# A graph block's node pass with the feed-forward done for two tiles at a time

## What was changed

The feed-forward is done for pairs of tiles. One step does `ffn_up` for both tiles (moving operand 250 columns wide instead of 125), the next does `ffn_down` for both. Each is cut in two parts, one ahead of group 4 of the step and one between groups 4 and 5. Before, groups 4 and 5 stood next to each other, between up and down. The step without feed-forward is 24 instead of 10 and 18, and the first half is in step 3. A second bank holds the result of the odd tile. Two tiles and part of a third are left after the pass, as before three tiles. The scratch of the selection moves to other addresses. ScalarE instead of GpSimd clears part of the sums; VectorE's last low parts of the table come ahead of the splitting of the bias; the output leaves in 7 chunks instead of 12.

```diff
-LATER = (10, 18)
-TURNED = 4
+LATER = (24,)
-FINAL_CHUNKS = ((0, 1), (15, 16), (1, 3), (16, 18), (3, 6), (18, 20), (6, 9), (20, 22), (9, 12), (22, 24), (12, 15), (24, 25))
+FINAL_CHUNKS = ((0, 2), (15, 17), (2, 6), (17, 21), (6, 11), (21, 25), (11, 15))
...
+        def ffn_half(t):
+
+            r = t - 3 - sum(k < t for k in LATER)
             return r if r >= 0 and t not in LATER else None
...
-            pool.memset(planes[:, 5:2 * RELS, 0:LOW], 0.0).then_inc(acc_cleared, 1)
...
+                if i == 0:
+                    clear(planes[:, 5:2 * RELS, 0:LOW]).then_inc(acc_cleared, 1)
...
+            def gelu(j, quarter):
+                n = pair_width(j)
+                act.wait_ge(hid_done, 4 * j + quarter + 1)
+                wait_past(act, y_done, 2 * j)
+                for k in range(2):
+                    c = 2 * quarter + k
+                    last = act.activation(hT[:, c, 0:n], bank[4 + quarter % 2][:, k * n:(k + 1) * n], ACT.Gelu_apprx_tanh,
                                           bias=fb1[:, c:c + 1])
                 last.then_inc(gelu2_done, 1)
...
-            take_bias()
             invert_deviation(7)
             normalize(7)
+            take_bias()
+            low_parts(23, 25)
             split_bias()
-            low_parts(23, 25)
...
+            def ffn_up(j, quarter):
+                n = pair_width(j)
+                if quarter == 0:
+                    pe.wait_ge(xt3_done, min(2 * j + 2, TILES))
+                    wait_past(pe, y_kept, 2 * j)
+                wait_past(pe, gelu2_done, 4 * j + quarter - 1)
+                for k in range(2):
+                    c = 2 * quarter + k
+                    for h in range(2):
+                        last = pe.matmul(bank[4 + quarter % 2][:, k * n:(k + 1) * n], w1[:, h, c * P:(c + 1) * P],
+                                         xt3[j % 2][:, h, 0:n], start=h == 0, stop=h == 1)
+                last.then_inc(hid_done, 1)
+
+            def ffn_down(f, half, counted):
+
+                y, j, at = y_bank(f), f // 2, f % 2 * TOK
+                pe.wait_ge(gelu2_done, 4 * j + (4 if f % 2 or half else 2))
...
                 for c in range(4 * half, 4 * half + 4):
-                    last = pe.matmul(y, hT[:, c, :], w2[:, c, :], start=False, stop=c == HCHUNKS - 1)
+                    last = pe.matmul(y, hT[:, c, at:at + TOK], w2[:, c, :], start=False, stop=c == HCHUNKS - 1)
...
+            def ffn_part(t, part):
+
+                half = ffn_half(t)
+                if half is None:
+                    return
+                if half % 2 == 0:
+                    ffn_up(half // 2, 2 * part)
+                    ffn_up(half // 2, 2 * part + 1)
+                else:
+                    ffn_down(half - 1 + part, 0, t)
+                    ffn_down(half - 1 + part, 1, t)
...
                 agg_at(3)
-                if f is not None:
-                    ffn_up(f, 0)
-                    ffn_up(f, 1)
+                ffn_part(t, 0)
                 agg_at(4)
+                ffn_part(t, 1)
                 agg_at(5)
-                if f is not None:
-                    ffn_down(f, 0, t)
-                    ffn_down(f, 1, t)
```

More of the change, by code:

```diff
@@ L36 @@
 CAP_NODE = 1060
-LATER = (10, 18)
-TURNED = 4
+LATER = (24,)
+SELECT = 2512
 NODES = WIN // RELS
@@ L264, in gps_block @@
         inverse = work[:TOK, 4562:4566]
-        hT = work[:, 1500:2500].rearrange("p (c n) -> p c n", c=HCHUNKS)
+        hT = work[:, 512:2512].rearrange("p (c n) -> p c n", c=HCHUNKS)
         n_xt = work[:, 2512:2762].rearrange("p (h n) -> p h n", h=2)
@@ L271, in gps_block @@
         xn2 = work[:, 3786:4042]
-        xt3 = [ctmp[:, 250 * k:250 * k + 250].rearrange("p (h n) -> p h n", h=2) for k in range(TURNED)]
+        xt3 = [ctmp[:, 500 * k:500 * k + 500].rearrange("p (h n) -> p h n", h=2) for k in range(2)]
         junk = work[:, 4292:4548]
@@ L358, in node_groups, with tiles_down, pair_width, y_bank @@
             return range(first_group(t), first_group(t + 1)) if 0 < t < TILES else range(0)
-        def ffn_tile(t):
-            r = t - 2 - sum(k < t for k in LATER)
+        def ffn_half(t):
+            r = t - 3 - sum(k < t for k in LATER)
             return r if r >= 0 and t not in LATER else None
-        def ffn_before(t):
-            return sum(ffn_tile(k) is not None for k in range(t))
+        def tiles_down(t):
+            return sum(2 for k in range(t) if ffn_half(k) is not None and ffn_half(k) % 2)
+        def pair_width(j):
+            return min(2, TILES - 2 * j) * TOK
+        def y_bank(f):
+            return bank[(6, 4)[f % 2]][:TOK, 0:C]
         def wait_normalized(eng, i):
@@ L736, in take_turned @@
                 act.wait_ge(turned2, r + 1)
[L737 to L746, removed]
+                wait_past(act, hid_done, 4 * (r // 2 - 1))
+                act.activation(xt3[r // 2 % 2][:, :, r % 2 * TOK:(r % 2 + 1) * TOK],
+                               bank[3][:, 0:2 * TOK].rearrange("p (h n) -> p h n", h=2), ACT.Copy).then_inc(xt3_done, 1)
+            def gelu(j, quarter):
[5 more added lines that the diff above has]
+                    last = act.activation(hT[:, c, 0:n], bank[4 + quarter % 2][:, k * n:(k + 1) * n], ACT.Gelu_apprx_tanh,
                                           bias=fb1[:, c:c + 1])
@@ L751, in keep @@
                 act.wait_ge(y_done, f + 1)
-                act.activation(kept(Tile(None, f), 0), bank[6][:TOK, 0:C].rearrange("p (r n) -> p r n", r=RELS), ACT.Copy)\
+                act.activation(kept(Tile(None, f), 0), y_bank(f).rearrange("p (r n) -> p r n", r=RELS), ACT.Copy)\
                    .then_inc(y_kept, 1)
             def node_step(t):
-                s, r, f = t - 1, t - 2, ffn_tile(t)
+                s, r, half = t - 1, t - 2, ffn_half(t)
                 if 0 <= s:
@@ L770, in node_step @@
                        .then_inc(tanh_done, 1)
-                if f is not None:
-                    gelu(f, 0)
-                    gelu(f, 1)
+                if half is not None and half % 2 == 0:
+                    for quarter in range(4):
+                        gelu(half // 2, quarter)
+                if half is not None and half % 2 == 1:
+                    keep(half - 1)
+                    keep(half)
                 if t < TILES:
@@ L783, in node_step @@
                     last.then_inc(count_ready, 1)
-                if f is not None:
-                    keep(f)
             for t in range(TILES + 1):
                 node_step(t)
+            for quarter in range(4):
+                gelu(11, quarter)
             take_turned(TILES - 1)
[L790 to L793, removed]
+            keep(22)
+            keep(23)
+            for quarter in range(4):
+                gelu(12, quarter)
+            keep(24)
             act.wait_ge(weights_chosen, 1)
@@ L798, in _ @@
                 y = kept(Tile(None, i), 0)
-                act.activation(y, y, ACT.Copy, scale=work[:TOK, i:i + 1]).then_inc(y_weighed, 1)
+                act.activation(y, y, ACT.Copy, scale=work[:TOK, SELECT + i:SELECT + i + 1]).then_inc(y_weighed, 1)
         @block.vector
@@ L1269, in field @@
             def field(at, n):
-                return work[:T, at:at + n]
+                return work[:T, SELECT + at:SELECT + at + n]
             w, sign, hi_i, lo_i, hi, lo = (field(32 * k, S) for k in range(6))
@@ L1285, in _ @@
             steps_row = field(1100, 60).rearrange("p (d o) -> p d o", d=4)
-            cmp = work[:T, 300:300 + 15 * S].rearrange("p (d s) -> p d s", d=15)
+            cmp = field(300, 15 * S).rearrange("p (d s) -> p d s", d=15)
             low = field(700, S)
-            steps_of_one = field(1240, 60).rearrange("p (d o) -> p d o", d=4)
+            steps_of_one = field(1040, 60).rearrange("p (d o) -> p d o", d=4)
             for d in range(4):
@@ L1328, in _ @@
             dve.memset(equal[:, S:S + 1], 0.0)
-            a, b = sums = [work[:T, 860 + 64 * k:860 + 64 * k + 64] for k in range(2)]
+            a, b = sums = [field(860 + 64 * k, 64) for k in range(2)]
             for s_ in sums:
@@ L1601, in ffn_up @@
                     for h in range(2):
-                        last = pe.matmul(bank[4 + half][:, k * TOK:(k + 1) * TOK], w1[:, h, c * P:(c + 1) * P],
-                                         xt3[f % TURNED][:, h, :], start=h == 0, stop=h == 1)
+                        last = pe.matmul(bank[4 + quarter % 2][:, k * n:(k + 1) * n], w1[:, h, c * P:(c + 1) * P],
+                                         xt3[j % 2][:, h, 0:n], start=h == 0, stop=h == 1)
                 last.then_inc(hid_done, 1)
@@ L1606, in ffn_down @@
             def ffn_down(f, half, counted):
-                y = bank[6][:TOK, 0:C]
-                pe.wait_ge(gelu2_done, f * 2 + half + 1)
+                y, j, at = y_bank(f), f // 2, f % 2 * TOK
+                pe.wait_ge(gelu2_done, 4 * j + (4 if f % 2 or half else 2))
                 if half == 0:
```

(40 more changed lines are left out.)

## The computation

```python
xn = _layernorm(x)
h  = gnn(xn)                    # per relation: sum over edges, / count, @ rel_weight[r]; plus root term, gate
x  = x + h + mix(xn)            # linear attention with 8 heads and a small feed-forward
z  = _layernorm(x)
weights = z @ wr + br           # routing: top 1562 of 3125, the last one dropped
y  = gelu(z @ w1 + b1) @ w2 + b2        # w1 256x1024, w2 1024x256
out = x + z + where(selected, y * weights, 0)
```

## Where the time went without the edit

| what | value |
|---|---|
| median of three runs | 610.29 us |
| the profiled execution, its span | 609.06 us, 607.3 us |
| TensorE busy | 543.5 us, 89% |
| VectorE busy | 472.2 us, 78% |
| GpSimd busy | 416.8 us, 69% |
| ScalarE busy | 253.2 us, 42% |
| chain that ended last | PE 73%, DVE 14%, issue 4%, DMA 3% |
| TensorE busy from 275 to 555 us | 271.24 of 280 us, granted clock 0.99 |
| GpSimd gather, L541 | 392, 963 ns each |

### Profiler output for the unedited kernel

One profiled execution on the slowest core, in us unless ns is written; L12 is line 12 of the kernel. 1 busy time (PEld: TensorE's weight loads), 2 busy tenths in 40 slices (PEclk: granted clock), 3 DMA queues, 4 the chain that ended last, 5 costly groups with the idle time before them and its releaser, 6 DMA issues.

```text
span 607.3 us, 14518 instructions
## 1 busy us (share of the span) xinstructions
PE 543.5 (89%) x4515; PEld 469.2 (77%) x4516; DVE 472.2 (78%) x1885; ACT 253.2 (42%) x689; POOL 416.8 (69%) x452
## 2 busy tenths in 40 slices
PE   3448999979999989999999899999997999999980
PEld 3435666658999878899899788999996899999870
DVE  5976988866576588877878887788888788887766
ACT  4833543325766424343343333333332334344331
POOL 8657777776777777777777777777777777760005
PEclk9658999987999989999999999999998999999995
DMA  9537679782555644444444444444444444440007
GB/s 239 166 110 198 185 201 265 212 275 87 158 154 166 188 131 131 130 130 128 132 129 132 129 138 129 141 134 131 137 131 131 132 131 131 131 129 20 2 3 209
DMA packets 58905, 87.11 MB, mean 143 GB/s; under 512 B 13502, under 2 KB 45773, under 8 KB 58830
## 3 DMA queue, kind: packets, MB, share of 16 engines
q0 software_dynamic: 18816, 51.41, 30.6%
q1 hardware_dynamic: 39067, 33.39, 18.7%
q10 hardware_dynamic: 946, 1.39, 0.8%
HBM read 70.14 MB, written 16.00 MB: 142 GB/s over the span
## 4 chain that ended last, share of the span: by engine, by line
PE 73%; DVE 14%; issue 4%; DMA 3%; ACT 2%; DVEq 2%; POOL 1%; SPq 1%; POOLq 0%
PE bank L1602 15%; PE bank L1615 13%; PE bank L1583 12%; PE bank L1387 9%; PE bank L1451 4%; PE bank L1525 3%; PE bank L1535 3%; PE bank L1573 3%; PE bank L1391 2%; PE bank L1365 2%; PE bank L1459 2%; DVE node_w L1352 2%; DMA acc<-in_x 1%; DMA rows<-table,src_t 1%; POOL rows L541 1%
## 5 line engine op out<-in xcount | busy, mean ns | idle before, releaser
L541 POOL DMA_INDIRECT rows<-table,src_t x392 | 377.7, 963 | 128.3 <-issue 100.9
L1387 PEld LDWEIGHTS bank<-onehot,rows 128*128 128x128 f16 x1568 | 86.9, 99 | 40.7 <-issue 32.4
L1387 PE MATMUL bank<-onehot,rows 128*128 128x96 f16 x1568 | 98.5, 207 | 16.0 <-issue 5.4
L972 DVE TENSOR_TENSOR acc<-bank,acc 128x192 f32 x196 | 69.1, 353 | 48.1 <-PE bank L1391 43.8
L1583 PE MATMUL bank<-node_w,acc 128*125 128x256 f32 x400 | 98.0, 389 | 0.0
L1602 PE MATMUL bank<-ctmp,node_w 128*128 128x125 f32 x800 | 95.7, 277 | 0.2
L1602 PEld LDWEIGHTS bank<-ctmp,node_w 128*128 128x128 f32 x800 | 91.4, 192 | 1.3 <-ACT ctmp L738 0.9
L1615 PE MATMUL bank<-node_w,work 128*125 128x256 f32 x400 | 90.9, 379 | 0.0
L959 DVE TENSOR_SCALAR onehot<-keyrow,key_t 128x96 f16<-128x96 f16 x392 | 83.0, 267 | 7.4 <-issue 1.8
L1583 PEld LDWEIGHTS bank<-node_w,acc 128*125 128x125 f32 x400 | 74.9, 192 | 11.0
L1615 PEld LDWEIGHTS bank<-node_w,work 128*125 128x125 f32 x400 | 72.9, 188 | 9.9
(11 more groups left out here) (243 smaller groups left out, 783.3 us busy)
## 6 DMA issues: line engine op xcount, KB each, us to landing
rows<-table,src_t POOLq DMA_INDIRECT x392
xt_d<-acc SPq DMA_DIRECT2D x25, 125.0 KB
work<-xt_d SPq DMA_DIRECT2D x25, 125.0 KB
work<-xn_d SPq DMA_DIRECT2D x24, 128.0 KB
work<-base_d SPq DMA_DIRECT2D x24, 128.0 KB
xn_d<-acc SPq DMA_DIRECT2D x25, 112.0 KB
base_d<-work SPq DMA_DIRECT2D x25, 112.0 KB
acc<-in_x SPq DMA_DIRECT2D x5, 448.0 KB
```

What stands on the lines that cost most here:

```text
L541: return pool.indirect_dma_start(into, None, table, bass.IndirectOffsetOnAxis(ap=idx, axis=0))
L972: dve.tensor_tensor(acc4[:, :, :, ds(col, NODES)], sums, acc4[:, :, :, ds(col, NODES)], ALU.add)
L1387: pe.matmul(bank[b][:, h * WIN:(h + 1) * WIN], rows_k[k][:, part * C + h * P:part * C + (h + 1) * P], hot_k[k], start=k == 0 and part == 0 ...
```

## A guess before measuring

It took TensorE to bound the node pass, VectorE close behind. Its terms summed as 610.3 - 10 - 2.5 - 1 - 2 + 27 + 2 = 624 us; a little off gave 622 us, 80% range 604 to 631.

## Measured

Change in run time: +4.9%.

The changed kernel took 637.48 us, the median of four runs (635.55 to 639.01), beside 609.79 us of the kernel before in the same comparison: a ratio of 1.049, 95% interval 1.0454 to 1.0526. It is 27.7 us slower, where 622 us had been forecast; the measured time lies above the range of 604 to 631 us. The profiled execution took 637.13 us, its span is 635.3 us.

What follows compares the result with a forecast made beforehand.

Steps and rivals of the forecast that it cites:

- the wait in each step: Node pass, after steps of six groups: TensorE's group 3 waits 1.9 us for VectorE's second add, 14 times, 27 us.
- the pairs: Feed-forward up in the node pass: about 6.75 us for two tiles instead of 7.68, eleven times, saving 10 us of TensorE.
- the late group: Group 5 ending its step delays VectorE's blend and next adds: 27 us of TensorE waits, plus 2 at the first gelu.
- the moved skipped step: Node pass, the step without feed-forward placed elsewhere: about 2 us gained.
- the stores: Output leaving in fewer stores: about 1 us gained.
- the start: Before the gathers: VectorE's 3.34 us cast beside GpSimd's clear goes away, gathers begin some 3 us sooner, 2.5 counted.
- A rival in the forecast: Node pass: VectorE catches up in five-group steps, group 3 waits under 0.5 us, about 600 us; chance of faster 0.22.
- the gelu: Feed-forward: the later tanh may hold up the first gelu for 2 to 3 us more; 2 entered in the sum.

Runs made afterwards that it cites:

- the start alone: The kernel before, with ScalarE instead of GpSimd clearing part of the sums and the last low parts ahead of the bias splitting: 603.65 us, ratio 0.9935.

## Looking back

### Why the prediction was right in direction and too low

**What failed.** The direction and the wait in each step were forecast rightly. Two terms of the sum were mis-sized: the pairs were to save 10 us and saved about 3, and the late group was to cost 29 us, counted as waits alone, and cost about 36. Two small gains, 2 us for the moved skipped step and 1 us for the stores, did not show at all; the start gave 1.2 us more than counted.

**The main cause.** The changed kernel is slower because group 5 of a step comes after the second half of the feed-forward. VectorE works in the order of its program and blends a tile only after adding the step's last group, so its 7 us from the blend to the second add of the next step begin at the step's border, and TensorE waits there. With that one line moved back the changed kernel took 601.1 us, 6 us less than the kernel before; with that one line alone moved in the kernel before it took 643.64 instead of 607.34 us. The place of group 5 is worth about 36 us in either kernel (637.48 - 601.1 across two comparisons, 35 us by their ratios; 643.64 - 607.34 within one), more than the whole loss of 27.7 us; the rest of the change gains. In what follows "with group 5 in front" means the changed kernel with that one line moved back, and a step is counted from one root-term product of TensorE (`own`) to the next.

The Trainium skill, page "TensorE: Matmul & The Clock Gate", section "Architectural detail: the array is 16× 32×32, not 1× 128×128", says that ScalarE's and VectorE's queues are strict first-in first-out. The trace agrees: before the add at 389.24 us VectorE stood idle 3.17 us for TensorE's group, although ScalarE's tanh for the blend behind it had ended at 384.07 (changed kernel, 388 to 400 us).

```profile
389.24 0.36 DVE L984 TENSOR_TENSOR acc<-bank,acc 128x192 f32 x1 [3.17 <-PE bank L1403]
```

**The wait per step was right.** The prediction put 1.9 us on group 3 after each step of six groups. The trace has 1.56 us at group 2, which waits for the first add of the step, and 0.33 at group 3, 1.89 together. In steps 4 to 22 there are thirteen such pairs of waits, 24.4 us in all, where fourteen and 27 us had been counted. A rival in the forecast, that VectorE catches up in the steps of five groups, was true only of the steps that follow those: these run at 14.53 to 14.55 us without a wait, and the others at 16.1 to 18.0 us.

**The price of the order was too small: 29 us forecast (27 of waits and 2 for the gelu), 36 measured.** The two profiled executions, with group 5 late and in front, differ by 33.4 us of span (the one in front took 603.69 us, 2.6 above its median). It is made of three parts, less 0.7 us outside them.

- Steps 4 to 23 as far as idle: 24.1 us more.
- The same steps as far as busy: 293.99 against 287.40 us for the same 2275 records, 6.6 us more. Eleven of the steps with waits have 0.2 to 0.3 us more each, 2.6 us in all. The bigger share, 2.0 us in each of steps 4 and 16, goes with the clock. In step 16, right behind waits of 1.56 and 0.33 us, 16 records of `ffn_down` took 4.96 us instead of 3.62, the granted clock of that step was 0.91 instead of 1.00, and the step took 17.99 us, where steps 10 and 22 with the same work and the same waits took 16.32 and 16.34: part of it ran at the lower of the two levels, 1.2 and 2.4 GHz. Step 4 shows the same (17.86 us, clock 0.90).
- Step 24, which has no feed-forward: 12.99 against 9.64 us. There TensorE waits 5.1 us for VectorE's adds instead of 2.1, and VectorE began the blend 0.3 us behind the step's start instead of 2.8 us ahead of it.

Steps 15, 16 and 17 in the changed kernel, then `ffn_down` in step 16, then the same three steps with group 5 in front (in rows of steps: us, TensorE busy and records, granted clock, DMA share, GB/s):

```profile
420.04:436.58 16.54, 14.65 (x120) 1.00 0.44 125
436.58:454.57 17.99, 16.11 (x112) 0.91 0.40 108
454.57:469.11 14.54, 14.50 (x121) 1.00 0.39 115
```

```profile
445.35 4.96 PE L1630 MATMUL bank<-node_w,work 128*125 128x256 f32 x16
```

```profile
404.74:419.27 14.53, 14.49 (x120) 1.00 0.46 133
419.27:433.40 14.13, 14.13 (x113) 1.00 0.48 137
433.40:447.93 14.53, 14.49 (x121) 1.00 0.45 130
```

From step 4 to step 23, steps without a wait take 14.10 to 14.55 us in either kernel; steps 15 and 16 of the changed kernel hold the waits, and step 16 the low clock as well. The expected 2 us from a late tanh that holds up the first gelu did not show: no wait of TensorE on ScalarE's gelu stands in the changed kernel's list of TensorE's waits.

**The gain of the pairs was too large: 10 us forecast, about 3 shown.** The forecast took 7.68 us for two single ups and 6.75 for a pair, 0.93 us saved eleven times. Both ends were off.

- The 3.84 us of a single up were read in a step ahead of the first skipped one, where the tile is turned in the same step and, by the timeline, the first weight load waits 0.19 us for ScalarE's copy. Behind step 10 a tile waits a step longer in its buffer, and the up takes 3.64 us, as in this piece of the chain (kernel before, 325 to 362 us).

```profile
355.29 3.64 PE bank L1602 x32
```

- A pair's up takes 3.45 us for each half, 6.9 in all, where it waits for nothing: 16 records of 250 columns cost what 16 records of 256 cost in `ffn_down` (3.46). And the pair is always turned in the same step, so the 0.2 us wait for the copy is back, and the two halves come to 7.1 us (chain with group 5 in front, 262 to 276 us).

```profile
266.94 3.65 PE bank L1616 x16
...
271.44 3.45 PE bank L1616 x16
```

So a pair saves 0.6 us against two single ups ahead of the first skipped step (7.68) and 0.2 us behind it (7.28). Whole steps agree: with group 5 in front, steps 4 to 9 took 86.38 us against 88.52 before, steps 13 to 17 71.84 against 72.19, steps 20 to 23 57.74 against 58.01, 2.8 us in fifteen steps.

**The start was right and larger.** 2.5 us were counted; the start alone in the old kernel gave 3.7 us by the medians (603.65 against 607.34). How much sooner the node pass begins is known less well: its first own product stands at 207.08 us before, at 202.94 and 204.44 in the two kernels with pairs, and at 205.22 with the start alone, one execution each. The trace shows the cast at 0.17 us instead of 3.34 once GpSimd's clear no longer runs beside it. The Trainium skill, page "SBUF — State Buffer", section "Who interferes with whom", says that VectorE and GpSimd share a pair of ports under an exclusive lock, for which casts can contend when their operands meet certain conditions. The trace agrees as far as it goes: a cast of six columns ended at 38.72 us, when the 2.81 us clear beside it did (38.70); that it waited for a port is not shown.

**The stores gave nothing.** 1 us was counted. From the first of VectorE's final adds to the end of the span it was 16.6 us before (590.67 to 607.3) and 16.65 after (618.65 to 635.3).

**The moved skipped step gave nothing, either.** 2 us were counted. With group 5 in front, step 24 took 9.64 us instead of 14.18, but the selection then began 14.9 us after the own product behind that step instead of 12.2, and took 26.4 us instead of 25.5. In both kernels three whole tiles' feed-forward, of tiles 22 to 24, is left for that stretch (not two and a part). Of the 4.5 us about 1 is left. The old skipped steps had been worth as much: steps 10 to 12 and 18 to 19 took 70.9 us in the kernel before, and 71.9 us with group 5 in front, with feed-forward in all of them.

Put together with the measured sizes: 36 us for the order, less 3.7 for the start and 2.6 for the rest, both by the medians, is about 30 us. The change as a whole was measured at a ratio of 1.049 (1.0454 to 1.0526), which is 28 to 32 us of 607; by its medians it is 27.7 us.

### What to carry to other kernels

When work on the engine that sets the pace is rearranged, look up which of its results the second engine needs before it may go on, and keep that result where it was: here VectorE, 78% busy, needs 12.8 us for its round of a step of five groups when TensorE doesn't hold it (around the skipped step 10 of the kernel before its blends start at 334.80 and 347.60 us), where such a step takes 14.2 us, and a last group 3.5 us later put both engines into each other's chain. Before a duration is used as the price of a unit of work, read it in several steps: here the row included a wait of 0.2 us that the later steps did not have, while each pair still pays it once, and that makes 0.6 of the 0.93 us counted as saved by a pair. And price a wait above its length, for what follows it can be slower too: here 24.1 us of idle time came with 6.6 us more busy time, 4.0 of it in two steps with a lower granted clock.

### What the runs showed of the hardware that was not expected

- Short waits of 1.56 and 0.33 us in a step that is otherwise full were followed, in some steps and not in others, by a lower granted clock: 0.91 in step 16 of the changed kernel, 0.90 in step 4, but 1.00 in steps 7, 9, 10 and 13 with nearly the same waits. The Trainium skill, page "TensorE: Matmul & The Clock Gate", section "Part 1: The HAM clock gate", says that the clock is set by how busy the engine has been recently, at one of two rates; which wait meets it can't be told from these traces.
- 250 and 256 moving columns of float32 cost the same here: 3.45 and 3.46 us for 16 records. For 125 columns 32 records cost 3.64 us, so twice the width in half the records saves 5% (6.9 against 7.28 us for two tiles).
